# Three layer normalisations moved from stages of their own into the loops of the cross-attentions ahead of them

**Trace summary.** The page is one execution under the profiler, slowest core; times in us unless marked ns, Lnnn a source line. Parts: engine busy times, 40 slices in busy tenths (PEclk is TensorE's granted clock), DMA queues, the critical chain, the costliest instruction groups (busy, mean ns, idle before and its releaser), DMA issues. The chain is left out here.

```text
span 2841.2 us, 83215 instructions
## 1 busy us (share of the span) xinstructions
PE 2468.6 (87%) x35827; PEld 2089.7 (74%) x35827; DVE 1713.5 (60%) x3397; ACT 1398.4 (49%) x3496; POOL 665.1 (23%) x862
## 2 busy tenths in 40 slices
PE   6999787999958999999997759977996766999888
PEld 5888555777746999999996548976775645999567
DVE  5777675666656433333324755657885776777663
ACT  3888424555532444444432324426884554777342
POOL 3111002212102300000000203432336535555200
PEclk9999898999988999999999859987999898999999
DMA  2110003212031100000000042332321001211100
GB/s 76 39 36 21 17 0 96 62 33 62 3 85 49 33 17 17 17 17 17 2 2 24 3 144 85 139 109 80 98 66 52 2 2 49 55 51 45 45 1 30
DMA packets 118221, 126.66 MB, mean 45 GB/s; under 512 B 10877, under 2 KB 110152, under 8 KB 117864
## 3 DMA queue, kind: packets, MB, share of 16 engines
q1 hardware_dynamic: 114024, 110.93, 12.7%
q0 software_dynamic: 3840, 10.49, 1.2%
HBM read 105.67 MB, written 15.73 MB: 43 GB/s over the span
## 5 line engine op out<-in xcount | busy, mean ns | idle before, releaser
L1030 ACT ACTIVATE s_ca_probs<-s_ca_scores,s_ca_neg_max 128x256 f32<-128x256 f32 x768 | 352.8, 477 | 35.0 <-DVE s_ca_neg_max L1074 25.5
L1074 DVE TENSOR_REDUCE s_ca_neg_max<-s_ca_scores 128x4 f32<-128x1024 f32 x192 | 234.3, 1221 | 54.5 <-PE s_ca_scores L936 27.0
L953 PE MATMUL s_ca_probs_flipped<-identity,s_ca_probs 128*128 128x128 f32 x1536 | 214.2, 284 | 11.4 <-ACT s_ca_probs L1030 10.4
L2064 DVE COPY s_mx_w_mixed<-s_mx_ps 128x512 f32<-128x512 f32 x256 | 163.7, 684 | 95.0 <-PE s_mx_ps L1910 81.5
L953 PEld LDWEIGHTS s_ca_probs_flipped<-identity,s_ca_probs 128*128 128x128 f32 x1536 | 168.1, 143 | 50.1 <-ACT s_ca_probs L1030 23.1
L2019 ACT COPY s_mx_w_mixed<-s_mx_ps 128x512 f32<-128x512 f32 x256 | 137.3, 589 | 108.1 <-PE s_mx_ps L1897 86.1
L620 PE MATMUL s_ln_flip<-identity,s_ln_xn 128*128 128x128 f32 x352 | 66.4, 372 | 108.4 <-DVE s_ln_xn L602 108.3
L1030 ACT ACTIVATION_READ_ACCUMULATOR s_ca_probs<-s_ca_scores,s_ca_neg_max 128x1 f32 x768 | 160.2, 209 | 0.0
L1037 ACT COPY s_ca_probsT<-s_ca_probs_flipped 128x512 f32<-128x512 f32 x192 | 115.1, 599 | 80.1 <-PE s_ca_probs_flipped L953 80.1
L857 POOL TENSOR_TENSOR s_ca_inv_spread<-s_ca_inv_sums,h_ca_own_half 128x128 f32<-128x128 f32 x192 | 72.6, 399 | 343.1 <-DVE s_ca_inv_sums L1096 343.1
L82 PE MATMUL s_cc_shared<-s_cc_ctxT_low,h_cc_wkv_high 128*128 128x256 f32 x512 | 146.2, 286 | 2.2 <-DVE s_cc_ctxT_low L1425 2.2
(11 more groups left out here) (513 smaller groups left out, 7374.5 us busy)
## 6 DMA issues: line engine op xcount, KB each, us to landing
h_ca_ctxT<-in_ctxT SPq DMA_DIRECT2D x96, 256.0 KB, 3.1
h_mx_w_by_input<-in_L_ffn_eW1T SPq DMA_DIRECT2D x16, 512.0 KB, 5.5
h_mx_w_by_hidden<-in_L_ffn_eW2T SPq DMA_DIRECT2D x8, 1024.0 KB
h_re_win<-in_L_ffn_W_in SPq DMA_DIRECT2D x8, 1024.0 KB, 5.9
h_ca_ctx<-in_ctx SPq DMA_DIRECT2D x32, 256.0 KB, 2.8
x_normed_transposed<-in_ctx SPq DMA_DIRECT2D x7, 1024.0 KB, 5.7
h_re_wout<-in_L_ffn_W_out SPq DMA_DIRECT2D x8, 512.0 KB, 3.9
choice_results<-s_rt_zeros SPq DMA_DIRECT2D x4, 1024.0 KB, 10.5
```

The lines of the kernel that those rows point to most:

```text
L953: last = nc.tensor.transpose(psT[u % len(psT)][:, 2 * a + c, :], PR[b % 2][:, 4 * n + 2 * h + a, c * P:(c + 1) * P], ident[:, :])
L1030: last = nc.scalar.activation(PR[b % 2][:, p, :], psS[:, p // 2, (p % 2) * NKEY:(p % 2 + 1) * NKEY], ACT.Exp, bias=nmax[b % 2][:, p:p + 1] ...
L1074: nc.vector.tensor_reduce(nmax[b % 2][:, 4 * n:4 * n + 4], psS[:, 2 * n:2 * n + 2, :].rearrange("p r (g k) -> p r g k", g=GR), AX_X, ALU.m ...
L2064: last = nc.vector.tensor_copy(part(int(name[1]), r), bank(j, r))
```

**Starting point.**

- median of 3 runs: 2845.28 us (2839.41 to 2845.95)
- profiled execution: time, span: 2843.08 us, 2841.2 us
- mean granted TensorE clock of the span: 0.939 of full speed
- busy: TensorE, VectorE, ScalarE, GpSimd: 87%, 60%, 49%, 23% of the span
- first cross-attention (62 to 299 us): PE, DVE, ACT, POOL busy: 236.02, 185.06, 190.93, 42.25 us
- third cross-attention (2400 to 2645 us): the same: 243.87, 185.40, 191.18, 142.52 us
- normalisation ahead of linear attention (304 to 319 us): PE busy, granted clock: 5.68 us, 0.77
- first 25 us of linear attention (319 to 344 us): PE busy, granted clock: 19.28 us, 0.80

**Computes.**

```python
def _layernorm(x, axis=-1, eps=1e-05):
    m = jnp.mean(x, axis=axis, keepdims=True)
    v = jnp.var(x, axis=axis, keepdims=True)
    return (x - m) / jnp.sqrt(v + eps)
...
def _L0_attn_ref(x, gamma, beta, Wqkv, Wout):
    residual = x
    xn = _layer_norm(x, gamma, beta)          # a second normalisation
    ...                                       # linear attention, 16 heads
    return residual + out @ Wout
...
x = x + _L0_xattn_ref(_layernorm(x), ctx_1024, ctx_1024, ...)        # 16 heads of 16, own K and V
x = x + _L0_attn_ref(_layernorm(x), L0_attn_gamma, L0_attn_beta, ...)
...
x = x + _L2_xattn_ref(_layernorm(x), ctx_1024, ctx_1024)             # the context itself is K and V
x = x + _L2_attn_ref(_layernorm(x), ...)                             # softmax, heads RMS-normed
...
x = x + _L3_xattn_ref(_layernorm(x), ctx_1024, ctx_1024, mask, ...)  # own K and V, masked keys
x = x + _L3_attn_ref(_layernorm(x), ...)                             # gated recurrence
```

**Modification.** The three normalisations behind the 16-wide cross-attentions (ahead of linear attention, of the RMS-normed heads and of the gated recurrence) lose their stages. A new class `GroupNorm` does their work in pieces. In the cross-attention's loop VectorE also aggregates each finished tile's mean and variance, and every four tiles sets a first guess of the inverse root with integer arithmetic; GpSimd refines it in three Newton steps at batches 9, 17 and 25, for four tiles at once, and normalises two tiles at a time one batch later or five; two batches after that TensorE turns them into `ca_out` and ScalarE stores them. The last four tiles are refined, normalised and turned inside the stage that follows. Weights of the next stages are now loaded within the cross-attention, behind the first four context loads (and masks), and the split of the RMS-normed heads' weights runs on GpSimd in batches 0 and 1. Held semaphores are put on the list that is cleared when it has 64 entries, instead of at the end.

```diff
+        sems = []
+
         def sem(name):
             s = nc.alloc_semaphore(unique(name))
-            kept.append(s)
+            sems.append(s)
             return s
 
         yield sb, sem
+    _pending.extend(sems)
 
...
-    def prepare(self, pool):
+    def prepare(self, pool, c):
         pool.wait_ge(self.s_wq, 16)
-        for c in range(KC):
-            pool.tensor_copy(self.WH[:, c, :], self.W[:, c, :]).then_inc(self.s_wh, 1)
-            pool.wait_ge(self.s_wh, c + 1)
-            pool.tensor_tensor(self.WL[:, c, :], self.W[:, c, :], self.WH[:, c, :].bitcast(F32), ALU.subtract).then_inc(self.s_wl, 1)
+        pool.tensor_copy(self.WH[:, c, :], self.W[:, c, :]).then_inc(self.s_wh, 1)
+        pool.wait_ge(self.s_wh, c + 1)
+        pool.tensor_tensor(self.WL[:, c, :], self.W[:, c, :], self.WH[:, c, :].bitcast(F32), ALU.subtract).then_inc(self.s_wl, 1)
...
+class GroupNorm:
+
+    GROUP = 4
+    MAGIC = 0x5f3759df - 0x400000
+    STEPS = 3
+
+    def __init__(self, sb, sem, X, XNT, ident, ST, twice=False, affine=None, residual=False):
+        self.X, self.XNT, self.ident, self.ST = X, XNT, ident, ST
+        self.affine, self.residual, self.roots = affine, residual, 2 if twice else 1
+        n = self.roots
+        self.XN = sb("gn_rows", [P, 4, DIM])
+        self.MV = sb("gn_mean_variance", [P, TILES, 2])
+        self.half, self.bits = sb("gn_half_variance", [P, TILES, n]), sb("gn_half_bits", [P, TILES, n], I32)
+        self.root, self.step = sb("gn_inverse_root", [P, TILES, n]), sb("gn_newton_step", [P, TILES, n])
+        self.shift, self.gain, self.back = sb("gn_shift", [P, TILES]), sb("gn_gain", [P, TILES]), sb("gn_back", [P, TILES])
+        self.col = sb("gn_columns", [P, 2, KC])
...
+    def statistics(self, dve, i):
+        dve.bn_stats(self.ST[:, i, :], self.X[:, i, :]).then_inc(self.s_st, 1)
+        dve.wait_ge(self.s_st, i + 1)
+        dve.bn_aggr(self.MV[:, i, :], self.ST[:, i, :]).then_inc(self.s_mv, 1)
+
+    def guess(self, dve, g):
+        n, t = self.roots, slice(g * self.GROUP, (g + 1) * self.GROUP)
+        half, bits, root = self.half[:, t, :], self.bits[:, t, :], self.root[:, t, :]
+        link = Chain(dve, self.s_dve, g * (n + 1))
+        dve.wait_ge(self.s_mv, (g + 1) * self.GROUP)
+        link(dve.tensor_scalar(half[:, :, 0], self.MV[:, t, 1], 0.5, 0.5 * EPS, ALU.mult, ALU.add))
+        if n == 2:
+            link(dve.tensor_scalar(half[:, :, 1], self.MV[:, t, 1], 0.5 * (1.0 + EPS), 0.5 * EPS * EPS, ALU.mult, ALU.add))
+        link(dve.tensor_scalar(bits, half.bitcast(I32), 1, None, ALU.logical_shift_right))
+        dve.tensor_scalar(root.bitcast(I32), bits, -1.0, float(self.MAGIC), ALU.mult, ALU.add).then_inc(self.s_guess, 1)
+
+    def refine(self, eng, g):
+        t = slice(g * self.GROUP, (g + 1) * self.GROUP)
+        half, root, step, mean = self.half[:, t, :], self.root[:, t, :], self.step[:, t, :], self.MV[:, t, 0]
+        shift, gain, back = self.shift[:, t], self.gain[:, t], self.back[:, t]
+        link = Chain(eng, self.s_newton, g * (4 * self.STEPS + 1 + self.residual))
+        eng.wait_ge(self.s_guess, g + 1)
+        for _ in range(self.STEPS):
+            link(eng.tensor_tensor(step, root, root, ALU.mult))
+            link(eng.tensor_tensor(step, step, half, ALU.mult))
+            link(eng.tensor_scalar(step, step, -1.0, 1.5, ALU.mult, ALU.add))
+            link(eng.tensor_tensor(root, root, step, ALU.mult))
+        if self.residual:
+            eng.tensor_scalar(gain, root[:, :, 0], 1.0, 1.0, ALU.mult, ALU.add)
+            link(eng.tensor_tensor(back, mean, root[:, :, 0], ALU.mult))
+            eng.tensor_scalar(back, back, -1.0, 0.0, ALU.mult, ALU.add)
+        link(eng.tensor_tensor(shift, mean, root[:, :, self.roots - 1], ALU.mult))
+        eng.tensor_scalar(shift, shift, -1.0, 0.0, ALU.mult, ALU.add).then_inc(self.s_scale, 1)
+
+    def normalise(self, pool, u):
+        pool.wait_ge(self.s_scale, 2 * u // self.GROUP + 1)
+        if u >= 2:
+            pool.wait_ge(self.s_f, u - 1)
+        for k in range(2):
+            i = 2 * u + k
+            last = pool.tensor_scalar(self.XN[:, i % 4, :], self.X[:, i, :], self.root[:, i, self.roots - 1:self.roots], self.shift[:, i:i + 1],
+                                      ALU.mult, ALU.add)
+        last.then_inc(self.s_n, 1)
+        if self.residual:
+            pool.wait_ge(self.s_n, u + 1)
+            for k in range(2):
+                i = 2 * u + k
+                last = pool.tensor_scalar(self.X[:, i, :], self.X[:, i, :], self.gain[:, i:i + 1], self.back[:, i:i + 1], ALU.mult, ALU.add)
+            last.then_inc(self.s_back, 1)
+
+    def flip(self, pe, u, dst):
+        dst = dst.rearrange("p (c k n) -> p c k n", c=KC, k=2)
+        pe.wait_ge(self.s_n, u + 1)
+        for k in range(2):
+            for c in range(KC):
+                last = pe.transpose(dst[:, c, k, :], self.XN[:, 2 * (u % 2) + k, c * P:(c + 1) * P], self.ident[:, :])
+        last.then_inc(self.s_f, 1)
+
+    def store(self, act, u, src):
+        cols = slice(2 * u * P, (2 * u + 2) * P)
+        src = src.rearrange("p (c n) -> p c n", c=KC)
+        act.wait_ge(self.s_f, u + 1)
+        if self.affine:
+            act.wait_ge(self.s_col, 32)
+            for c in range(KC):
+                last = act.activation(self.XNT[:, c, cols], src[:, c, :], ACT.Identity, bias=self.col[:, 1, c:c + 1], scale=self.col[:, 0, c:c + 1])
+        else:
+            last = act.copy(self.XNT[:, :, cols], src)
+        last.then_inc(self.s_out, 1)
...
-def cross_attention(nc, X, ST, QT, ident, ones, held, mask=None):
+def cross_attention(nc, X, ST, QT, ident, ones, held, norm, mask=None, loads=(), ahead=None):
...
+        NORM = {b: 2 * (b // 8 - 1) + (b % 8 == 5) for b in range(8, NB) if b % 8 in (3, 5)}
+        TURN = {b + 2: u for b, u in NORM.items()}
...
-                for b in range(NB):
+                for b in range(held.NCT):
+                    load(b)
+                for weights in loads:
+                    weights.load(sp)
+                norm.load(sp)
+                for b in range(held.NCT, NB):
                     load(b)
...
+                    if ahead and b < KC:
+                        ahead(pool, b)
+                    if b >= 9 and b % 8 == 1:
+                        norm.refine(pool, (b - 9) // 8)
+                    if b + 1 in NORM:
+                        norm.normalise(pool, NORM[b + 1])
...
                 for b in range(NB):
                     flip(b, 0)
+                    if b in TURN:
+                        pe.wait_ge(s_at, b)
+                        pe.wait_ge(s_we, (b - 1) // 2)
+                        norm.flip(pe, TURN[b], psO[:, :])
...
                         project_values(b + 1)
+                    if b in TURN:
+                        pe.wait_ge(norm.s_out, TURN[b] + 1)
                     attend(b)
                 finish(TILES - 1)
...
                     turned(b, 0)
+                    if b in TURN:
+                        norm.store(act, TURN[b], psO[:, :])
                     if OWN and b + 2 < NB:
                         keys(b + 2)
...
                 def statistics(i):
                     dve.wait_ge(s_we, i + 1)
-                    nc.vector.bn_stats(ST[:, i, :], X[:, i, :])
+                    norm.statistics(dve, i)
+                    if i % 4 == 3:
+                        norm.guess(dve, i // 4)
...
-def linear_attention(nc, X, ST, XNT, ident, held):
+def linear_attention(nc, X, ST, XNT, ident, held, norm):
...
                 nc.gpsimd.memset(VS[:, :, P:P + 1], 1.0).then_inc(s_one, 1)
+                norm.refine(pool, 3)
+                for u in (6, 7):
+                    norm.normalise(pool, u)
...
                 attend(0)
+                norm.flip(pe, 6, psN[:, :])
                 body(1, 0)
+                pe.wait_ge(norm.s_out, 7)
+                norm.flip(pe, 7, psN[:, :])
                 with pe.Fori(2, LAST) as i:
                     body(i, i - 1)
...
+                norm.store(act, 6, psN[:, :])
+                result(0)
+                take(3)
+                exponentiate(2)
+                norm.store(act, 7, psN[:, :])
+                act.wait_ge(norm.s_out, 8)
+                with act.Fori(2, LAST - 1) as i:
                     result(i - 1)
                     take(i + 2)
...
                 body(0)
+                dve.wait_ge(norm.s_back, TILES // 2)
                 with dve.Fori(1, LAST) as i:
...
-def normed_heads(nc, X, XNT, QKT, VA, ident, held, softmax):
+def normed_heads(nc, X, XNT, QKT, VA, ident, held, softmax, norm):
...
                     normalise(t)
+                    if t in (2, 4):
+                        norm.normalise(pool, 5 + t // 2)
                     if t + 3 < TILES:
                         low(t + 3)
...
                         project(t)
+                    if t in (8, 10):
+                        u = 2 + t // 2
```

(103 more changed lines are left out.)

**Predicted.** The prediction took TensorE to bound the first and third cross-attentions (236.02 of 237 us), with hardly any GpSimd slack in the second. Terms: -39.6 - 4 + 9 + 8 + 8 + 1.5 = -17 us, so 2828 us, range 2812 to 2845.

**Outcome.** The kernel needs nearly the same time, 0.28% less.

The changed kernel takes 2832.86 us in the median (2827.42 to 2839.31), the kernel before, timed beside it, 2840.77 us: ratio 0.9972, 95% interval 0.9963 to 0.9981. That is 8 us, where 17 had been forecast. The forecast range (2812 to 2845) holds the time; it also holds the time of the kernel before.

The account below looks back on a forecast made before the run.

Parts of the forecast that it names:

- What is removed: Three standalone normalisations ahead of linear attention, the RMS-normed heads and the gated recurrence go, removing 39.6 us.
- The loops: Cross-attention loops: added transposes, waits, refinements and copies were to cost 4.5, 8 and 4.5 us.
- their ends: End of each cross-attention loop: the last group's aggregate, guess and part of the refinement cost about 1 us each.
- semaphore clears: More semaphore clears were to cost 1 to 2 us, entered in the sum as 1.5 us.
- an assumed 0.3: GpSimd refinement in the second cross-attention: 14 linked small operations at 0.3 us each, 4 us per refinement.
- the feared 0.8 us an operation: Rival: linked GpSimd operations cost 0.8 us, each refinement 11 us, total about 2860 us; slower by over 0.3%: chance 0.09.
- Nine delays of 5 to 8 us: Within the 2860 us rival: slow refinements hold back the cross-attentions' inverse sums in nine places by 5 to 8 us.
- The clock gives 4 us back: TensorE restarts after a shorter pause; linear attention began at mean granted clock 0.80, so 4 us were to be gained.
- 1.7 us in each following stage: Stages behind the cross-attentions: the last group's serial work costs 1.7 us each, within 8 us including the loop ends.

**Why the prediction had the direction right and the size twice too large.**

The main cause of the measured 8 us: three stages of normalisation, 39.7 us together, are gone, and 30.4 us came back in one profile of each kernel, 14.5 us in the cross-attentions ahead of them and 15.9 us in the stages behind (9.3 us net, near the medians' 8). In the stages behind, short VectorE operations waited for long GpSimd ones, TensorE's half-speed stretches fell on matmuls, and the last group's turns took their own time. The forecast had put about 21.5 us and 1 us there. Two misses partly cancelled, 7 us too dear in the cross-attentions and 15 us too cheap behind them, so the forecast's 17 us are closer to the result than its terms were. The range was wide enough to hold the kernel before as well. A gain of over 0.3% had been given a chance of 0.77 and one within 0.3% a chance of 0.14; the ratio 0.9972 is the second.

- **What is removed: right.** The forecast read 39.6 us from the ends of the three stages, and the profile after has no such stage.
- **The loops: right in kind, too dear.** The forecast had 4.5, 8 and 4.5 us for the three loops, 3 us for their ends and 1.5 us for semaphore clears. The loops grew by 3.2, 5.8 and 1.8 us, the ends by 3.7 us together, in which the clears were not separated. TensorE-bound loops paid less than their added transposes: eight cost 1.09 us in the loop, but a turn of four lengthened its batch by only 0.3 us. A linked operation on GpSimd took 0.28 us against an assumed 0.3, for which no row had been shown; each refinement cost the second loop 1.1 us where 1.5 had been put. So the feared 0.8 us an operation, with 2860 us in the end, did not come. (Nine delays of 5 to 8 us would by themselves have been 45 to 72 us, more than the 32 us that lead from the forecast to 2860.)
- **The clock gives 4 us back: wrong.** The reason given was that TensorE pauses for less, and the 4 us were meant for linear attention. Its first 25 us ran at a granted clock of 0.81 instead of 0.80, and the stage gained 1.0 us. A half-speed stretch of 6.8 us still came at the end of each cross-attention in the profile after, and now it lies over real work: the recurrence's first four matmuls took 3.75 us instead of 1.96 and the next four 3.11 instead of 1.88. Over the span, time at half speed went from 347 to 355 us, though that sum holds 23 us more in the softmax attention, which the change doesn't touch.
- **1.7 us in each following stage: wrong, and the step that failed.** Linear attention gained 1.0 us, but the RMS-normed heads took 8.2 us more and the recurrence 8.7 us. The forecast counted the last group's serial operations alone and never set them against what GpSimd does at that moment. In the heads a refinement step of 0.17 us waited 4.82 us for three memsets of 1.8 us. With the memsets put behind the refinement the heads took 67.8 us instead of 72.0, and the kernel ran at 0.9953 of the kernel before instead of 0.9972 (intervals 0.9936 to 0.9970 and 0.9963 to 0.9981, so the times alone don't tell the two apart). In another profile of the unrepaired heads the step waited 3.06 us, and the stage took 70.1 us. In the recurrence an operation of 0.43 us waited 4.23 us for one of 4.11 us on GpSimd. With GpSimd's scaling of the weights cut into pieces of 256 columns the stage took 58.3 us instead of 65.4, and the kernel 0.9932.
- **How much of that is the hold.** In the heads 2.3 to 4.5 us, and 3.7 to 4.0 us remain with the memsets out of the way. What those consist of was not separated; a table load of ScalarE (1.28 us), which used to happen in the normalisation, two turns and two pairs of normalisations on GpSimd (1.1 us a pair) and the memsets' new place are in them. In the recurrence pieces also help when nothing is moved (56.7 to 52.0 us). With pieces on both sides the change still costs the stage 5.1 to 6.3 us, so 2.4 to 3.6 us of its loss are a longer hold by the stage's length, and 4.1 to 5.4 us by the time to the stage's first output. The turns and their stores take 2.0 us, the start at half speed 1.7 us (in the kernel that also had the memsets behind the refinement); the rest is where further half-speed stretches fell.
- **What the kernels' times say of it.** Pieces took the kernel before to 0.9959 of its time (0.9945 to 0.9974) and the changed kernel from 0.9972 to 0.9932: 12 and 11 us. By this measure the change is worth 0.997 with the long operations and without them, and the longer hold in the recurrence rests on the traces alone.
- **Where each move stands.** By the stages' lengths the first pays: 14.8 us removed, 2.9 us given back (3.9 in the loop's stage, 1.0 gained behind). The second is worth nothing: with it undone, the same stretch of the program took 275.5 us instead of 276.7. The third removes 9.6 us and gives back 11.2 us (2.5 and 8.7), or 7.6 to 8.8 us if the weights are cut into pieces on both sides.
- **What is chance.** The softmax attention took 97.0 us in the changed kernel's profile and 88.7 before, but with the same code it took 88.6, 94.6, 88.4, 91.6 and 88.5 us in the five other variants, longer where more of it was at half speed. The 88.6 us are of a kernel that is the changed one up to and with this stage. So the 8.3 us are no fixed cost of the change; that the moves make such stretches likelier isn't excluded. They also make the two profiles differ by 4 us where the medians differ by 8.

With the memsets behind the refinement and the weights in pieces the kernel took 0.9921 (0.9906 to 0.9936) of the time before, 22 us, which is more than the 17 us that had been forecast. But the kernel before with its weights in pieces takes 12 us of that without any move; what the moves add to it is a ratio of about 0.996 (0.9921 / 0.9959), 11 us.

**What to carry to other kernels.**

Work moved out of a stage lands beside other engines' work: for each operation moved, look at what the engine that shares SBUF access with it is doing then, and keep long GpSimd operations (memsets, casts of weights) in pieces or behind short VectorE chains on which a pipeline's start depends; pieces cost GpSimd time (11.33 us for 8.30), so it needs slack. A stage with an idle TensorE also absorbs a half-speed stretch of the clock; here, when it went, that stretch fell on the matmuls behind it, so count no gain of clock for it. Measure a repair on the kernel before as well: cutting the weights into pieces looked like 11 us recovered from the change, and the kernel before gained 12 us by it. And compare a stage's length over several profiles of the same code before giving a cause to a few us: one stage ranged here from 88.4 to 97.0 us.

**What the runs showed of the hardware.**

- A VectorE TENSOR_SCALAR on 4 columns (0.17 us by itself) waited 4.82 us, through the rest of three GpSimd memsets that ran back to back (5.29 us), while TENSOR_TENSOR on the same columns took 0.16 us under the same memsets. In another profile of the same code it waited 3.06 us, to the end of the second of the three. Under a GpSimd TENSOR_TENSOR, VectorE's TENSOR_TENSOR on 4 columns took 0.60 to 0.65 us.
- Behind GpSimd operations of 256 columns, also back to back, a VectorE TENSOR_SCALAR of 0.43 us took 0.49 to 0.65 us, and a scan of 1.22 us took 1.22 to 1.38 us where it had taken 3.38 us beside operations of 1536 columns. The wait is mutual: such a piece took 0.85 us with VectorE idle and up to 1.60 us beside a scan.
- The Trainium skill, page "SBUF — State Buffer", section "SBUF: two separate sides", has the holder keep the pair for the whole instruction. The traces agree: the waits of 1.32, 3.06 and 4.82 us each ended within 0.03 us of the end of a memset. But which memset it was differed (the second of three or the third), so a wait can span several instructions of the holder.
- The linked step on GpSimd was 0.28 us from start to start on 4 columns, on VectorE 0.20 us.
